# Gated sums and the last product scale moved to GpSimd, compression fed from a sorted copy, the product transposed into three buffers, patch weights in thirds, new orders

## The diff under test

- `gated_sum` on VectorE loses its additions, and is now `gate_weights`. GpSimd does them as `gated_add`: for each tile a product of both halves with the two gates and an addition to `h`, each on 256 columns.
- The scale with which the down product is written (`pq[..., 5]`) is computed by GpSimd (`floor_scale`) and no longer by VectorE.
- `lnr` holds both halves of the transposed layernorm sorted by token modulo 4; `compress` reads both from it, where it read the lower half from `lnq` at a stride of four.
- The DMA transposes the product directly into `ptt`, of which there are three, and VectorE casts it there in place; `pti` is gone. The transposition waits for the down product of three tiles before.
- The patch weights are loaded and split in three pieces and not two, the first two of them ahead of the first image tile.
- All five lists of steps, and the banks that the steps use, are in a new order.

```diff
-        lnr = sb("lnr", [P, R, LN // R], F32)
+        lnr = sb("lnr", [P, 2, R, LN // R], F32)
...
-        pti = sb("pti", [P, 2, NK, P], I16)
-        ptt = sb("ptt", [P, 2, NK, P], BF16)
+        ptt = sb("ptt", [P, TB, NK, P], BF16)
...
-                k = slice(j * KP // 2, (j + 1) * KP // 2)
+                k = slice(j * KP // WT, (j + 1) * KP // WT)
                 sp.dma_start(w_tok[:, k, :], a["w_tok"][:, k, :]).then_inc(S[f"tok{j}_in"], 16)
...
                 sp.wait_ge(S["p16_ready"], t + 1)
-                free(sp, S["ptt_ready"], t - 1)
+                free(sp, S["dn_ps"], t - TB + 1)
                 n = tile_rows(t)
-                sp.dma_start_transpose(pti[:, t % 2, :, 0:n], p16[0:n, t % 2, :]
+                sp.dma_start_transpose(ptt[:, t % TB, :, 0:n].bitcast(I16), p16[0:n, t % 2, :]
                                        ).then_inc(S[f"turned{t % 2}"], 16)
...
-            load_x(0)
-            load_x(1)
             load_tok(0)
             load_tok(1)
+            load_x(0)
+            load_tok(2)
+            load_x(1)
             load_x(2)
...
                 for r in range(R):
-                    for k, src in enumerate((lnq[:, c + r:c + PAIR:R], lnr[:, r, c // R:c // R + CC])):
-                        m = mm(bank[b][:, 0:CC], w_c[:, 2 * r + k, :], src, start=(r + k == 0), stop=(r == R - 1 and k == 1))
+                    for k in range(2):
+                        m = mm(bank[b][:, 0:CC], w_c[:, 2 * r + k, :], lnr[:, k, r, c // R:c // R + CC], start=(r + k == 0), stop=(r == R - 1 and k == 1))
...
                     act.copy(lnq[:, c0:c0 + w], bank[b][:, c:c + w])
-                    m = act.copy(lnr[:, :, c0 // R:(c0 + w) // R],
-                                 bank[b][:, P + c:P + c + w].rearrange("p (c r) -> p r c", r=R))
+                    halves = bank[b][:, 0:2 * P].rearrange("p (k c) -> p k c", k=2)[:, :, c:c + w]
+                    m = act.copy(lnr[:, :, :, c0 // R:(c0 + w) // R], halves.rearrange("p k (c r) -> p k r c", r=R))
...
-            def gated_sum(b):
+            def gate_weights(b):
...
                 tt(gw[0:n, s, 0:w, :], lg[0:n, s, 0:w, :], lmax[0:n, s, 0:w].unsqueeze(2).to_broadcast([n, w, 2]), ALU.mult
                    ).then_inc(S["gw_ready"], 1)
-                dve.wait_ge(S["gw_ready"], b + 1)
-                for t in range(first, last):
-                    for j in range(2):
-                        hh = h[0:n, t % NH, j * LD:(j + 1) * LD]
-                        m = dve.scalar_tensor_tensor(hh, pr[0:n, t % NPR, j, 0:LD], gw[0:n, s, t - first, j:j + 1], hh,
-                                                     ALU.mult, ALU.add)
-                    m.then_inc(S["h2_ready"], 1)
...
-                ts(pq[0:n, b, 5:6], pq[0:n, b, 0:1], au[0:n, s, 3, i:i + 1], w_floor[0:n, :], ALU.mult, ALU.max).then_inc(S["pinv_ready"], 1)
...
-                free(dve, S["dn_ps"], t - 1)
                 n = tile_rows(t)
-                dve.tensor_copy(ptt[:, t % 2, :, 0:n], pti[:, t % 2, :, 0:n]).then_inc(S["ptt_ready"], 1)
+                whole = ptt[:, t % TB, :, 0:n]
+                dve.tensor_copy(whole, whole.bitcast(I16)).then_inc(S["ptt_ready"], 1)
...
+            def gated_add(t):
+
+                b, s, i = in_batch(t)
+                n = tile_rows(t)
+                pool.wait_ge(S["gw_ready"], b + 1)
+                both = pr[0:n, t % NPR, :, 0:LD]
+                pool.tensor_tensor(both, both, gw[0:n, s, i, :].unsqueeze(2).to_broadcast([n, 2, LD]), ALU.mult
+                                   ).then_inc(S["gpr_ready"], 1)
+                pool.wait_ge(S["gpr_ready"], t + 1)
+                hh = h[0:n, t % NH, :].rearrange("p (j c) -> p j c", j=2)
+                pool.tensor_tensor(hh, hh, both, ALU.add).then_inc(S["h2_ready"], 1)
+
+            def floor_scale(t):
+
+                k, s, i = in_batch(t)
+                n, b = tile_rows(t), t % 4
+                pool.wait_ge(S["floor_ready"], k + 1)
+                pool.wait_ge(S["pmax_ready"], t + 1)
+                pool.tensor_scalar(pq[0:n, b, 5:6], pq[0:n, b, 0:1], au[0:n, s, 3, i:i + 1], w_floor[0:n, :], ALU.mult, ALU.max
+                                   ).then_inc(S["pinv_ready"], 1)
```

More of the change, by code:

```diff
@@ new lines, in _ @@
+            turn_ln1(0, 4)
+            turn_ln1(1, 5)
+            weight_total(1, 6)
+            turn_ln1(2, 7)
+            setup(0)
+            embed_high(3, 1)
+            embed_low(3, 1)
+            embed_high(4, 2)
+            embed_low(4, 2)
+            pe.wait_ge(S["scaled"], 1)
+            embed_high(5, 3)
+            pe.wait_ge(S["scaled"], 4)
+            turn_ln1(3, 6)
+            embed_low(5, 3)
+            project_qk(0, 1)
+            project_qk(1, 4)
+            pe.wait_ge(S["h_ready"], 5)
@@ new lines, in _ @@
+            compress(0, 2)
+            project_v(0, 5)
+            embed_high(6, 7)
+            embed_low(6, 7)
+            turn_ln1(4, 6)
+            pe.wait_ge(S["h_ready"], 6)
+            embed_high(7, 3)
+            pe.wait_ge(S["rest_ready"], 1)
+            turn_ln1(5, 1)
+            pe.wait_ge(S["rest_ready"], 2)
+            weight_total(2, 4)
+            embed_low(7, 3)
+            pe.wait_ge(S["v_ready"], 1)
+            embed_high(8, 5)
+            pe.wait_ge(S["h_ready"], 7)
@@ new lines, in _ @@
+            turn_ln1(6, 7)
+            pe.wait_ge(S["ln1t_ready"], 5)
+            embed_high(9, 6)
+            pe.wait_ge(S["scaled"], 7)
+            project_qk(2, 4)
+            pe.wait_ge(S["h_ready"], 8)
+            project_qk(3, 3)
+            pe.wait_ge(S["cg_ready"], 1)
+            compress(1, 2)
+            embed_low(8, 5)
+            embed_low(9, 6)
+            project_global(0, 1)
+            score(0, 0, 7)
+            score(0, 1, 2)
+            pe.wait_ge(S["h_ready"], 9)
@@ new lines, in _ @@
+            scores_t(8, 3, 1)
+            pe.wait_ge(S["prod_ready"], 7)
+            turn_heads(7, 2)
+            pe.wait_ge(S["sh_read"], 10)
+            down(0, 5)
+            pe.wait_ge(S["aot_ready"], 7)
+            down(1, 7)
+            pe.wait_ge(S["sg_ready"], 8)
+            project_out(6, 0)
+            pe.wait_ge(S["dn_read"], 1)
+            turn_z(4, 5)
+            pe.wait_ge(S["aot_ready"], 8)
+            project_out(7, 2)
+            embed_low(15, 4)
+            pe.wait_ge(S["prod_ready"], 8)
@@ new lines, in _ @@
+            up(4, 1, 1, 4)
+            pe.wait_ge(S["zt_ready"], 6)
+            down(2, 3)
+            pe.wait_ge(S["exp_ready"], 53)
+            embed_high(16, 7)
+            weigh(8, 1, 0)
+            pe.wait_ge(S["sg_ready"], 9)
+            pe.wait_ge(S["sg_ready"], 10)
+            up(5, 0, 5, 1)
+            pe.wait_ge(S["prod_ready"], 9)
+            turn_ln1(14, 2)
+            embed_low(16, 7)
+            pe.wait_ge(S["dn_read"], 3)
+            turn_ln1(15, 3)
+            pe.wait_ge(S["prod_ready"], 10)
@@ new lines, in _ @@
+            pe.wait_ge(S["ln1t_ready"], 15)
+            up(5, 1, 4, 2)
+            pe.wait_ge(S["sg_ready"], 11)
+            down(3, 5)
+            pe.wait_ge(S["ot_ready"], 9)
+            scores_t(9, 4, 0)
+            pe.wait_ge(S["h_ready"], 17)
+            project_qk(8, 7)
+            project_qk(9, 3)
+            pe.wait_ge(S["prod_ready"], 11)
+            scores_t(9, 5, 1)
+            pe.wait_ge(S["sg_ready"], 12)
+            turn_out(8, 4)
+            pe.wait_ge(S["prod_ready"], 12)
@@ new lines, in _ @@
+            turn_heads(8, 7)
+            embed_high(19, 0)
+            weigh(9, 1, 3)
+            down(4, 1)
+            pe.wait_ge(S["h_ready"], 18)
+            turn_out(9, 2)
+            down(5, 4)
+            pe.wait_ge(S["aot_ready"], 9)
+            project_out(9, 7)
+            turn_heads(9, 3)
+            pe.wait_ge(S["v_ready"], 5)
+            compress(4, 5)
+            pe.wait_ge(S["dn_read"], 5)
+            project_out(10, 1)
+            project_out(11, 2)
+            embed_low(19, 0)
@@ new lines, in _ @@
+            pe.wait_ge(S["exp_ready"], 58)
+            scores_t(10, 5, 2)
+            embed_low(20, 7)
+            embed_low(21, 0)
+            pe.wait_ge(S["exp_ready"], 59)
+            weigh(10, 0, 1)
+            down(6, 4)
+            turn_z(9, 3)
+            pe.wait_ge(S["exp_ready"], 62)
+            turn_z(10, 2)
+            weigh(10, 1, 1)
+            pe.wait_ge(S["prod_ready"], 18)
+            down(7, 6)
+            pe.wait_ge(S["dn_read"], 7)
+            turn_z(11, 4)
+            pe.wait_ge(S["zt_ready"], 10)
@@ L1402, in _ @@
+            embed_low(23, 0)
+            pe.wait_ge(S["s_read"], 67)
+            embed_high(24, 4)
+            pe.wait_ge(S["s_read"], 68)
+            turn_shifts(12, 2)
+            pe.wait_ge(S["s_read"], 69)
+            scores_t(11, 0, 6)
+            pe.wait_ge(S["s_read"], 70)
+            scores_t(11, 1, 3)
+            pe.wait_ge(S["s_read"], 71)
+            scores_t(11, 2, 5)
             pe.wait_ge(S["rest_ready"], 13)
```

(301 more changed lines are left out.)

3074 lines of the change are left out of this document (1377 added, 1697 removed).

## What the kernel has to compute

```python
h = patches(x) @ W.T + b                       # 196 tokens an image, 768 -> 256
n = layernorm(h)
# local half: 8 heads of 16, causal, over the 196 tokens, from n[..., :128]
local = causal_attn(n[..., :128] @ w_lqkv + b_lqkv) @ w_lproj + b_lproj
# global half: four tokens compressed to one (49 an image), upper half of the result
cg = (n.reshape(B, T // 4, 4 * C) @ w_comp + b_comp)[..., 128:]
glob = repeat(causal_attn(cg @ w_gqkv + b_gqkv) @ w_gproj + b_gproj, 4)
g = softmax(concat([local, glob]) @ w_gate + b_gate)
h = h + concat([g[..., 0:1] * local, g[..., 1:2] * glob])
# ffn: bitlinear quantises each row to 127 levels and the weights to -s, 0, s
y = layernorm(h)
h = h + bitlinear(silu(bitlinear(y, w_gate)) * bitlinear(y, w_up), w_down)   # 256 -> 1024 -> 256
```

## Baseline

| | |
|---|---|
| time, median of 3 runs | 376.21 us (375.92 to 380.02) |
| the profiled execution | 377.69 us, span of its slowest core 375.9 us |
| PE busy | 321.4 us (85%) |
| DVE busy | 287.4 us (76%) |
| ACT busy | 235.5 us (63%) |
| POOL busy | 158.7 us (42%) |
| mean DMA | 100 GB/s, 37.55 MB |

### Its profile

The page is one execution under the profiler, slowest core; times in us unless marked ns, Lnnn a source line. Parts: engine busy times, 40 slices in busy tenths (PEclk is TensorE's granted clock), DMA queues, the critical chain, the costliest instruction groups (busy, mean ns, idle before and its releaser), DMA issues. The chain is left out here.

```text
span 375.9 us, 9458 instructions; the slowest of 8 cores (367.4 to 375.9 us)
## 1 busy us (share of the span) xinstructions
PE 321.4 (85%) x3232; PEld 253.3 (67%) x3248; DVE 287.4 (76%) x805; ACT 235.5 (63%) x500; POOL 158.7 (42%) x345
## 2 busy tenths in 40 slices
PE   0974889998999899998979998999998999874944
PEld 0963679976898676876858777788786766532423
DVE  3347886868349899999998874645898999999990
ACT  4151434533566599998859752265455999897772
POOL 7033558999324111424667966522330212103222
PEclk9978899999999999999989999899999999996895
DMA  7871395572153420325763999007451013223252
GB/s 208 311 237 49 78 268 165 140 173 78 48 101 87 100 19 16 74 56 116 124 159 88 133 122 142 14 6 116 81 98 38 2 45 72 58 60 82 58 108 67
DMA packets 57313, 37.55 MB, mean 100 GB/s; under 512 B 37058, under 2 KB 53426, under 8 KB 56882
## 3 DMA queue, kind: packets, MB, share of 16 engines
q1 hardware_dynamic: 57266, 36.95, 46.4%
HBM read 15.02 MB, written 3.21 MB: 48 GB/s over the span
## 5 line engine op out<-in xcount | busy, mean ns | idle before, releaser
L2609 DVE TENSOR_REDUCE nmax<-bank 68x2 f32<-68x392 f32 (+2 forms) x104 | 57.6, 591 | 9.6 <-PE bank L677 6.3
L1953 ACT ACTIVATE pt<-bank 128x392 f32<-128x392 f32 (+2 forms) x112 | 45.7, 475 | 18.3 <-PE bank L719 14.7
L580 PE MATMUL bank<-w_hi,x_hi 128*128 128x256 f32 (+1 forms) x150 | 43.4, 320 | 9.0 <-ACT w_hi L1857 9.0
L803 PE MATMUL bank<-w_up,zt 128*128 128x512 bf16 (+1 forms) x184 | 47.1, 389 | 4.5 <-issue 1.7
L583 PE MATMUL bank<-w_lo,x_hi 128*128 128x256 f32 (+1 forms) x150 | 41.6, 308 | 0.5 <-DVE w_lo L2482 0.3
L811 PE MATMUL bank<-w_dn,ptt 128*128 128x256 bf16 (+1 forms) x200 | 29.8, 300 | 13.1 <-DVE ptt L2762 13.1
L3345 POOL TENSOR_TENSOR res<-res,h 128x256 f32<-128x256 f32 (+1 forms) x25 | 18.4, 737 | 52.2 <-ACT res L2038 52.1
L3338 POOL TENSOR_TENSOR x_lo<-xt,x_hi 128x768 fp32r<-128x768 f32 (+1 forms) x18 | 31.9, 1777 | 17.7 <-ACT x_hi L1865 8.9
L580 PEld LDWEIGHTS bank<-w_hi,x_hi 128*128 128x128 f32 (+1 forms) x150 | 32.0, 213 | 10.1 <-issue 9.2
L3267 POOL TENSOR_TENSOR ve<-mv,eps 128x1 f32<-128x1 f32 (+2 forms) x34 | 6.8, 199 | 74.2 <-DVE mv L2692 39.7
L2019 ACT ACTIVATE sg<-bank,au 128x512 f32<-128x512 f32 (+1 forms) x50 | 33.2, 685 | 4.8 <-PE bank L803 4.1
(11 more groups left out here) (172 smaller groups left out, 886.4 us busy)
## 6 DMA issues: line engine op xcount, KB each, us to landing
xt<-in_x SPq DMA_DIRECT2D x24, 384.0 KB, 4.5
qs<-part SPq DMA_DIRECT2D x48, 98.0 KB, 3.5
ks<-part SPq DMA_DIRECT2D x48, 98.0 KB, 3.9
out<-res SPq DMA_DIRECT2D x24, 128.0 KB, 2.0
gks<-gpart SPq DMA_DIRECT2D x24, 49.0 KB, 2.6
gqs<-gpart SPq DMA_DIRECT2D x24, 49.0 KB, 3.1
prod<-in_ffn_gate SPq DMA_DIRECT2D x1, 1024.0 KB, 10.5
pr_room<-in_ffn_up SPq DMA_DIRECT2D x1, 1024.0 KB, 13.4
```

The source lines that it names most:

```text
L580: mm(o, x_hi[:, t % XB, k, 0:n], w_hi[:, k, :], start=(k == 0), stop=False)
L803: m = mm(bank[b][0:n, :], zt[:, t % 2, k, 0:n], w_up[:, k, c:c + HALF], start=(k == 0), stop=(k == 1))
L1953: act.activation(dst, src, ACT.Exp, scale=HD ** -0.5).then_inc(S["exp_ready"], 1)
L2609: dve.tensor_reduce(o, i, AX_X, ALU.max, negate=True).then_inc(S["s_read"], 1)
```

## Measured

The edit saved 4.9% of the run time.

| | before | after |
|---|---|---|
| time | 376.2 us | 358.7 and 358.8 us |
| profiled execution | 377.69 us | 358.82 us |
| span of its slowest core | 375.9 us | 357.0 us |
| PE busy, span less PE busy | 321.4, 54.5 us | 316.5, 40.5 us |
| DVE / ACT / POOL busy | 287.4 / 235.5 / 158.7 us | 271.4 / 245.1 / 197.1 us |

The ratio is 0.951 (95% interval 0.941 to 0.962). By the medians the gain is 17.4 us, where 6.7 had been forecast, and the time lies 2.2 us under the forecast range. Two further executions of the changed kernel took 373.5 and 373.7 us with two cores of the eight at a granted clock of 0.89; such executions are left out here and in all that follows, and with them, where spans of single cores are compared, every die (a group of four cores) that holds such a core.

The account below looks back on a forecast made before the run. TensorE was taken to bound the kernel through the middle, with VectorE busy in the tail. Middle 4, start 1.5 and tail 2 make 7.5 us, less about 1 us for new waits: 369.5 us, between 361 and 379.

Parts of the forecast that it names:

- new waits: Whole kernel: waits brought by the change, about 1 us taken off the summed gain of 7.5 us.
- VectorE's relief: Tail: gated sums and scale leave VectorE, 6 us over the last seven tiles; net gain counted 2 us.
- The feared stall of the last tiles' sums: Tail: GpSimd's sums, about 1.5 us a tile, four in a row 6 us, keep VectorE waiting before tile 18's product.
- Compression: Middle: sorted instead of strided reads give back up to 4.8 us of TensorE time; 4 us counted.
- The start: TensorE's 9.0 us wait for first patch weights: about 0.24 MB less to land, smaller first cast; 1.5 us counted.
- Third buffer: Tail: with a freer VectorE it shortens the down product's 13.1 us wait on the cast; no separate size.

## Afterwards

### Why the prediction fell short

**The direction held, the size didn't.** A gain of 6.7 us to 369.5 us was forecast, with a range from 361 us; the kernel took 358.8 us, a gain of 17.4 us. The step that failed is the sum's treatment of the new lists of steps: but for the first loads it put them at nothing, and took about 1 us off for new waits. They are the main cause of the gain: with the new lists and none of the changed steps the kernel took 368.4 us, so the orders alone give 8.6 us. A second step was mis-sized: VectorE's relief was put at 2 us net and measured 6.6.

TensorE's time on the slowest core, one execution each, in us (a lower granted clock shows as more busy time):

| | before | changed | new lists, old steps | changed, sums and scale on VectorE | changed, weights prepared late |
|---|---|---|---|---|---|
| idle, 0 to 60 | 20.6 | 14.2 | 14.7 | 15.4 | 19.8 |
| idle, 60 to 300 | 12.7 | 7.7 | 10.8 | 11.9 | 6.8 |
| idle, 300 to the end | 21.3 | 18.6 | 21.9 | 22.0 | 19.9 |
| busy | 321.4 | 316.5 | 319.4 | 315.1 | 320.5 |
| span | 375.9 | 357.0 | 366.8 | 364.3 | 367.0 |

**Where the orders give it.** Of the 9.1 us by which the new lists with the old steps shorten the span, 5.8 are idle time of TensorE in the first 60 us. Before, VectorE's list put the sum, the scale and the clips of the first two feed-forward weights behind the fifth image tile: from 31.9 to 51.5 us they stood between the tiles, and TensorE worked 21.4 us of the 30 between 30 and 60 us. In the changed kernel the same weights are loaded earlier and summed from 18 us on, in a stretch in which VectorE had time (13.5 us of work between 15 and 30 us where it did 6.8), and TensorE works 29.3 of those 30 us. With only these steps put back late in the changed kernel, TensorE worked 24.0 of the 30 us, and the kernel took 367.7 and 368.8 us, 9 to 10 us longer. That is more than late weights cost by themselves: in the new order of the loads the third weight, which needs the first one's buffer, then holds up the image tiles behind it (no transfer from 36 to 44 us, ScalarE waits up to 9.2 us for a tile), and another 1.8 us is a bank that this kernel had to wait for. Put early in the kernel before, where the rest of the old lists stayed, the same piece gave only 1.9 us: TensorE still waited 7.0 us on layernorms between 20 and 60 us, and its own list had no patch product there to fill them. So what the early weights are worth depends on the lists around them, 1.9 us in the old and less than 9 us in the new, and such prices don't add up. That the orders give 8.6 us is measured; how it divides among the weights, TensorE's own order and the loads is not. The trace of before had shown the place: TensorE idle 8.6 us between 30 and 60 us, nearly as long as the 9.5 us of the first 15, with waits of 2.1 and 3.1 us behind a weight sum. The prediction read the first 15 us, one middle stretch and the tail, and not that one; in the new lists the loads of the weights and their sums move up.

**VectorE's relief: the right step, sized from the tail alone.** Forecast was a net gain of 2 us, from the tail. With the sums and the scale back on VectorE the kernel took 365.4 us, so the move is worth 6.6 us, once the lists are made for it. Of TensorE's idle time it saves 3.4 us after 300 us, and 4.2 us between 60 and 300 us, which the sum had left out: in the stretches where VectorE is over 35 of 40 us busy (from 100, 180 and 260 us) TensorE worked 5.6 us more with the sums on GpSimd. A TensorE that is busy 38.8 of 40 us, as it was before the change from 100 to 140 us, looked as if it had nothing to gain from VectorE there.

**The feared stall of the last tiles' sums.** VectorE's wait for GpSimd's sums was forecast to cost part of the tail's gain. At 1.3 us a tile (1.5 had been estimated) the sums are slow on GpSimd, but in the changed kernel VectorE waits only 1.0 us in all before the statistics that need them: the new lists give it other work meanwhile. The fear was sound for another order: with the four changed steps in the old lists, the sums just ahead of their batch's factors and each scale just ahead of its residual addition, VectorE waited 22.5 us for the sums and ScalarE 19.2 us for the scales, and the kernel took 399.6 us.

**Compression: 4 us were counted, about 1.4 us arrived.** TensorE's busy time for it (both halves, overlapping matmuls counted once) fell from 19.4 to 15.5 us, as forecast. With the strided read put back into the changed kernel one execution took 360.1 us, 1.3 us more, and the mean span of a core was 356.6 us (16 spans) against 355.2 us (24 spans), for 3.6 us more of such matmuls. The prediction counted nearly all of the saving, in a middle where TensorE was 97% busy; in which waits the rest went wasn't traced.

**The start: 1.5 us were counted, nothing clear showed.** TensorE's first wait fell from 9.0 to 8.7 us, and in three other kernels with thirds in the new load order it was 8.9, 9.1 and 9.5 us. What has to land first had been put about 0.24 MB lower; by the sizes it is 0.26 MB (1.18 against 0.92), so the size wasn't the error. With two thirds of the weights ahead of it, the first image tile is cast at 7.2 us; before, the cast of the second had ended at 7.1 us. The load order moved the wait from the weights to the tile. With halves in the new load order (the new lists with the old steps) the wait was 10.6 us, so the thirds give 1.1 to 1.9 us in that order, and the order takes that back.

**Third buffer.** The wait of the down product on the cast fell from 13.1 to 4.8 us, but with two buffers and the new lists it was 4.9 us already, and with three buffers and the old lists still 11.9: the lists did that too. Sorted compression, third buffer and thirds together are 3.0 us (368.4 against 365.4 us, both with the sums on VectorE). The third buffer by itself wasn't run.

**The sum, as measured.** Added one after the other: orders 8.6, sorted compression with buffer and thirds 3.0, sums and scale 6.6: 18.2 us by these steps from 377.0 us (the kernel before as it ran beside the experiments; 376.2 beside the changed one) to 358.8 us.

The Trainium skill (Perfetto Trace Analysis, Optimization Strategy) says that where the most-contended engine changes over time, interleaving those regimes may help. That is what this trace shows between 15 and 60 us: VectorE 6.8 of 15 us busy and then 24.8 of 30, while TensorE went idle. Where TensorE had been idle it was also granted less clock. Its granted clock from 36 to 44 us, after its idle time, was 0.79 of 2.4 GHz before (part of the stretch at 1.2 GHz) and 1.00 after:

```profile
36.00:44.00 8.00, 6.28 (x33) 5.17 (x34) 6.99 (x10) 3.58 (x8) 3.54 (x5) 0.79 0.18 47
```

```profile
36.00:44.00 8.00, 7.99 (x62) 7.26 (x61) 7.63 (x17) 5.50 (x13) 5.75 (x11) 1.00 0.81 169
```

From 30 to 36 us it is the other way round, 0.98 before and 0.82 after, so between these two kernels the clock explains little: TensorE's busy time fell 4.9 us, of which the compression is 3.9. The Trainium skill (TensorE: Matmul & The Clock Gate, HAM oscillation — how this bites in real kernels) tells of TensorE being throttled again after waits; by that the late weights would cost more than the waits themselves, and the trace agrees: with them put back late, the span grew 10.0 us, of which TensorE's busy time is 4.0 (320.5 against 316.5 us, slowest cores) for the same products, with a granted clock of 0.74 against 1.00 from 44 to 60 us.

What stays open: how the 8.6 us of the orders divide, since the early weights gave 1.9 us in the old lists and their undoing cost 9 to 10 us in the new ones, with the held-up loads and the 1.8 us wait that the undoing itself made; and whether the new choice of banks, which came with the lists, has a part in it.

### What to carry to other kernels

When a change re-orders the lists, read TensorE's idle time stretch by stretch and ask of each idle stretch which work stood in the releasing engine's list and could have run earlier; here the new lists alone gave 8.6 us, more than any of the named steps, and 5.8 us of TensorE's idle time went in the first 60 us, where one-off weight preparation had stood behind the fifth tile. A step moved to a slower, in-order engine is worth its relief only with a place in that engine's list: the same move was worth 6.6 us in lists made for it, and the changed steps together cost 23 us in the old ones. Ask too what a load that waits for a buffer holds up behind it: with the weights prepared late, the image tiles came late as well. Time taken off the busiest engine isn't gained in full, even at 97% busy: 3.6 us of matmuls gave about 1.4.

### What the runs showed of the hardware

GpSimd took 624 and 691 ns for the two operations of a tile's gated sum (256 columns), and 613 and 681 ns in the kernel of 399.6 us, so in these two kernels their cost hardly depends on what stands around them. Its scale of 128 values took 412 and 389 ns on average, where VectorE had taken 255: a step too small to matter in a sum of busy times, and still ScalarE waited 9.3 us for one of them when it stood late in GpSimd's list.
